# First attention of a four-layer kernel: placing chunk matrices on two engines, level products spread between projections, a shorter first level

## What was changed

- The products of level n are a function `level_products(h, n)`. Those of the first half no longer stand in one row: 0 and 1 come between the memory-gate projections and the key projection of the second half, 2 behind `input_gate(2)`, 3 behind `square_sums(1)`, 4 behind `input_gate(3)`; products 5 to 7 follow as before, behind the wait for `e_u_ready`. `project(1)` is issued in three pieces.
- The banks of the two batch elements are neighbours now (0 and 1, 2 and 3, 4 and 5), and `square_sums(1)` goes to PS[2].
- ScalarE's order in `projections(1)` follows: memory gate first, then keys, gate 2, queries, gate 3. The signal `k2_ready` of the square sums moves from the square to the copy behind it, in both halves.
- ScalarE places spans 64 and 32 (`place_wide`, ahead of `keys_turned`) and two of the four windows (`place_rest`, behind it). VectorE writes six masked products into the windows, span 16 among them (a sixth mask), waits for ScalarE ahead of the fifth, which shares banks with what ScalarE reads, and copies two windows. The outputs wait for both engines (`a_ready`, `a_rest`).
- Level 0 needs no scaled keys, as its factor is 1: product 1 takes the keys as they are, and the factor's first update is a copy. Three operations instead of four. The norm guard of the second half moves from behind level 1 to behind level 3.

```diff
-K_EXPERT = K_MASK + 5 * WIN
+K_EXPERT = K_MASK + 6 * WIN
...
-    for n, h in enumerate(LEVELS[:4]):
+    for n, h in enumerate(LEVELS[:5]):
...
+        PROJ_BANK = ((6, 7, 2, 3), (6, 7, 2, 3))
+        SS_BANK = (0, 2)
...
+        chunks = lambda t: t.rearrange("p (b c) n -> p b c n", b=B)
+
+        def products(bank, at, width):
+
+            pair = psum[:, 0:6, :].rearrange("p (q b) n -> p b q n", b=B)
+            return pair[:, :, bank, at:at + CH * width].rearrange("p b (c w) -> p b c w", w=width)
...
                 def keys():
                     act.wait_ge(proj_ps, 4 * h + 3)
-                    a(nc.scalar.activation(T1[:, cs], PS[2][:, :], ACT.Square), k2_ready)
-                    nc.scalar.copy(Kt[:, cs], PS[2][:, :])
+                    ps = PS[PROJ_BANK[h][2]]
+                    nc.scalar.activation(T1[:, cs], ps[:, :], ACT.Square)
+                    a(nc.scalar.copy(Kt[:, cs], ps[:, :]), k2_ready)
+
+                def queries():
                     act.wait_ge(proj_ps, 4 * h + 4)
-                    a(nc.scalar.activation(Rt[:, cs], PS[3][:, :], ACT.Copy, scale=SCALE), proj_ready)
+                    a(nc.scalar.activation(Rt[:, cs], PS[PROJ_BANK[h][3]][:, :], ACT.Copy, scale=SCALE), proj_ready)
 
                 def absolute():
                     act.wait_ge(proj_ps, 4 * h + 1)
@@ -684,11 +696,14 @@
                     signs()
                     a(nc.scalar.activation(dec[:, :], SM[:, S_DEC:S_DEC + C], ACT.Sigmoid), dec_ready)
                     keys()
+                    queries()
                 else:
-                    keys()
-                    gates(range(2, 4))
                     absolute()
                     signs()
+                    keys()
+                    gates(range(2, 3))
+                    queries()
+                    gates(range(3, 4))
...
+            def place_wide(h):
+
+                act.wait_ge(lvl_ps, (len(LEVELS) + 1) * (h + 1))
+                if h:
+                    act.wait_ge(o_ps, NT // 2)
+                for span in (64, 32):
+                    for w in range(P // (2 * span)):
+                        r0 = 2 * span * w
+                        ins = nc.scalar.copy(chunks(AT)[r0:r0 + span, :, :, r0 + span:r0 + 2 * span],
+                                             products(*WIDE[span], span)[r0:r0 + span])
+                    a(ins, wide_placed)
+
+            def place_rest(h):
+                act.wait_ge(windows_ready, h + 1)
+                for w in (2, 3):
+                    r0 = w * WIN
+                    ins = nc.scalar.copy(AT[r0:r0 + WIN, :, r0:r0 + WIN], WN[r0:r0 + WIN])
+                a(ins, a_rest)
...
             log_ss(1)
+            place_wide(0)
             keys_turned(0)
+            place_rest(0)
             exp_log()
             log_q(1)
             key_scale(1)
             gates(range(4, 8))
+            place_wide(1)
             keys_turned(1)
+            place_rest(1)
...
-            def project(h):
-
-                pe.wait_ge(shift_ready, B * (h + 1))
-                if h:
-                    pe.wait_ge(proj_ready, h)
-                else:
-                    pe.wait_ge(a_xnT, C * NG)
-                for w, lo, bank in ((memT_s, 0, 6), (memT_s, M, 7), (inT_s, M, 2), (inT_s, 0, 3)):
+            def project(h, which=range(4)):
+
+                if 0 in which:
+                    pe.wait_ge(shift_ready, B * (h + 1))
+                    if h:
+                        pe.wait_ge(proj_ready, h)
+                    else:
+                        pe.wait_ge(a_xnT, C * NG)
+                for i in which:
+                    w, lo = ((memT_s, 0), (memT_s, M), (inT_s, M), (inT_s, 0))[i]
+                    bank = PROJ_BANK[h][i]
...
             def square_sums(h):
-                pe.wait_ge(hidl_ready, 3 + h)
+                if h == 0:
+                    pe.wait_ge(hidl_ready, 3)
                 pe.wait_ge(k2_ready, h + 1)
-                mm(PS[h][:, :], K[:, K_ONE64:K_ONE64 + P], T1[:, h * HALF:(h + 1) * HALF]).then_inc(ss_ps, 1)
+                mm(PS[SS_BANK[h]][:, :], K[:, K_ONE64:K_ONE64 + P], T1[:, h * HALF:(h + 1) * HALF]).then_inc(ss_ps, 1)
...
+            def level_products(h, n):
+
+                cs = slice(h * HALF, (h + 1) * HALF)
+                span = ([0] + LEVELS)[n]
+                if n == 0:
+                    pe.wait_ge(kfin, h + 1)
+                    kk, qq = Kt[:, cs], Rt[:, cs]
+                else:
+                    pe.wait_ge(lvl_ready, len(LEVELS) * h + n)
+                    kk, qq = KTL[n % 2] if n > 1 else Kt[:, cs], QT[n % 2]
+                for b in range(B):
+                    rows = slice(b * M, (b + 1) * M)
+                    for j in range(CH):
+                        at = j * P
+                        if n <= 4:
+                            for w in range(P // WIN):
+                                w0 = at + w * WIN
+                                o = PS[2 * (n // 4) + b][:, (n % 4) * P + j * WIN:(n % 4) * P + (j + 1) * WIN]
+                                ins = mm(o[w * WIN:(w + 1) * WIN, :],
+                                         kk[rows, w0:w0 + WIN], qq[rows, w0:w0 + WIN])
+                        else:
+                            for w in range(P // (2 * span)):
+                                w0 = at + w * 2 * span
+                                o = PS[2 * WIDE[span][0] + b][:, WIDE[span][1] + j * span:WIDE[span][1] + (j + 1) * span]
+                                ins = mm(o[2 * span * w:2 * span * w + span, :], kk[rows, w0:w0 + span],
+                                         qq[rows, w0 + span:w0 + 2 * span])
+                ins.then_inc(lvl_ps, 1)
+
             input_gate(0)
             input_gate(1)
-            project(1)
-            for m in (2, 3):
-                pe.wait_ge(ch_ready, m - 1)
-                input_gate(m)
+            project(1, range(2))
+            pe.wait_ge(hidl_ready, 4)
+            level_products(0, 0)
+            level_products(0, 1)
+            project(1, range(2, 3))
+            pe.wait_ge(ch_ready, 1)
+            input_gate(2)
+            level_products(0, 2)
+            project(1, range(3, 4))
             square_sums(1)
+            level_products(0, 3)
+            pe.wait_ge(ch_ready, 2)
+            input_gate(3)
             pe.wait_ge(proj_ready, 2)
+            pe.wait_ge(ssm_ready, 2)
             pe.wait_ge(rwdiag_ready, 1)
+            level_products(0, 4)
+            pe.wait_ge(ch_ready, 4)
+            pe.wait_ge(e_u_ready, 2)
+            for n in range(5, len(LEVELS) + 1):
+                level_products(0, n)
+                keep_clock(6, 4)
             for h in range(2):
-                cs = slice(h * HALF, (h + 1) * HALF)
-
-                for n, span in enumerate([0] + LEVELS):
...
-                    ins.then_inc(lvl_ps, 1)
-                    if h == 0 and n == 4:
-                        pe.wait_ge(e_u_ready, 2)
-                    if h == 0 and n >= 4 or h and n >= 2:
-                        keep_clock(6, 4)
-                    if h and n == 1:
-                        keep_clock(6, 22)
+                if h:
+                    pe.wait_ge(a_ready, h)
+                    pe.wait_ge(ch_ready, NT // 2)
+                    for n in range(len(LEVELS) + 1):
+                        level_products(h, n)
+                        if n >= 1:
+                            keep_clock(6, 22 if n == 1 else 4)
 
                 pe.wait_ge(qk_ready, h + 1)
...
-                            pe.wait_ge(wide_placed, h + 1)
+                            pe.wait_ge(wide_placed, 2 * h + 1)
                             keep_clock(5, 12 + 16 * h)
...
+                pe.wait_ge(a_rest, h + 1)
...
-                v(V.tensor_scalar(MAXZ[h], PS[h][:, :], SS_MIN, None, ALU.max), ssm_ready)
+                v(V.tensor_scalar(MAXZ[h], PS[SS_BANK[h]][:, :], SS_MIN, None, ALU.max), ssm_ready)
...
-                V.tensor_tensor(q[:, :, 1, :], blocks(Rt[:, cs])[:, :, 1, :], F[:, :, 1, :], ALU.mult)
-                v(V.tensor_tensor(k[:, :, 0, :], blocks(Kt[:, cs])[:, :, 0, :], R[:, :, 0, :], ALU.mult), lvl_ready)
-                v(V.tensor_tensor(R[:, :, 0, :], R[:, :, 0, :], F[:, :, 1, span - 1:span].to_broadcast(shape), ALU.mult)).settle()
+                ins = V.tensor_tensor(q[:, :, 1, :], blocks(Rt[:, cs])[:, :, 1, :], F[:, :, 1, :], ALU.mult)
+                if n == 0:
+                    v(ins, lvl_ready)
+                    v(V.tensor_copy(R[:, :, 0, :], F[:, :, 1, :])).settle()
+                else:
+                    v(V.tensor_tensor(k[:, :, 0, :], blocks(Kt[:, cs])[:, :, 0, :], R[:, :, 0, :], ALU.mult), lvl_ready)
+                    v(V.tensor_tensor(R[:, :, 0, :], R[:, :, 0, :], F[:, :, 1, span - 1:span].to_broadcast(shape), ALU.mult)).settle()
                 v(V.tensor_tensor(F[:, :, 1, :], F[:, :, 1, :], F[:, :, 0, span - 1:span].to_broadcast(shape), ALU.mult)).settle()
...
-                    if h == 0 and n == 1:
```

(22 more changed lines are left out.)

38 lines of the change are left out of this document (3 added, 35 removed).

## The computation

```
shift = silu(causal_depthwise_conv(x, conv_w, conv_b))          # 4 taps
r, k  = split(shift @ in_proj_w.T)                              # M columns each
u     = sigmoid(x @ ch_gate_w0.T @ ch_gate_w1.T + ch_gate_b1) * x
mg    = shift @ mem_gate_w.T + mem_gate_b
sel, tau = softplus(mg[..., :M]), sigmoid(mg[..., M:])
g     = -sel * tau
k     = k / norm(k) * sel ** tau
def step(S, inp):
    r_t, k_t, u_t, g_t = inp
    S = exp(g_t)[..., None] * S + k_t[..., None] * u_t[:, None, :]
    return S, SCALE * einsum('bm,bmd->bd', r_t, S)
o     = scan(step, S0, (r, k, u, g))
out   = o + shift * residual_weight
```

## The kernel as it stood

| | us |
|---|---|
| median of 3 runs | 594.44 |
| lowest and highest | 591.39 and 597.96 |
| the profiled execution | 594.19 |
| its span, first to last instruction | 592.20 |
| mean granted TensorE clock, of 1 | 0.902 |

### Profiler output for the unedited kernel

The page is one execution under the profiler, slowest core; times in us unless marked ns, Lnnn a source line. Parts: engine busy times, 40 slices in busy tenths (PEclk is TensorE's granted clock), DMA queues, the critical chain, the costliest instruction groups (busy, mean ns, idle before and its releaser), DMA issues.

```text
span 592.2 us, 10524 instructions
## 1 busy us (share of the span) xinstructions
PE 490.8 (83%) x4057; PEld 334.4 (56%) x4057; DVE 361.4 (61%) x826; ACT 250.4 (42%) x471; POOL 244.9 (41%) x164
## 2 busy tenths in 40 slices
PE   1869789899899799796954508999999999999992
PEld 1423455556345355443523506888787878788882
DVE  5996668986568979878898732534434252615220
ACT  1896613012646464562413303534435262525330
POOL 4101103340414242332373771284665738393822
PEclk9997779769989899897885658999999999999997
DMA  8000000334500000000711327281817264461322
GB/s 267 1 1 1 3 1 2 105 126 171 173 8 1 0 2 2 0 1 0 247 40 51 125 85 230 76 213 23 229 60 171 86 145 139 92 167 20 37 25 31
DMA packets 37383, 46.71 MB, mean 79 GB/s; under 512 B 3041, under 2 KB 33378, under 8 KB 37346
## 3 DMA queue, kind: packets, MB, share of 16 engines
q1 hardware_dynamic: 30050, 36.70, 19.6%
q0 software_dynamic: 7296, 9.51, 8.6%
HBM read 28.62 MB, written 17.58 MB: 78 GB/s over the span
## 4 chain that ended last, share of the span: by engine, by line
PE 60%; DVE 22%; ACT 6%; issue 4%; POOL 4%; DMA 2%; SPq 0%; DVEq 0%; POOLq 0%
PE psum L884 56%; POOL xdisp L524 3%; DVE arena L1535 3%; PE psum L1066 1%; PE psum L1239 1%; DVE arena L1530 1%; DVE XNB L374 1%; DVE arena L1532 1%; PE psum L912 1%; DVE st L1292 1%; DVE arena L1542 1%; DVE arena L1540 1%; DVE XNC L374 1%; DVE arena L1426 1%; DMA X<-in_x 1%
## 5 line engine op out<-in xcount | busy, mean ns | idle before, releaser
L884 PE MATMUL psum<-arena 128*128 128x256 f16 (+6 forms) x2680 | 253.3, 265 | 10.5 <-DVE arena L1424 3.8
L884 PEld LDWEIGHTS psum<-arena 128*128 128x128 f16 (+5 forms) x2680 | 190.9, 107 | 60.3 <-issue 10.6
L1742 DVE SCALAR_TENSOR_TENSOR arena<-psum,arena 128x320 f16<-128x320 f32 x128 | 62.9, 491 | 140.4 <-ACT arena L862 140.1
L550 POOL TENSOR_TENSOR arena<-arena 128x2048 f16<-128x2048 f32 x14 | 63.0, 4519 | 77.5 <-DVE arena L1753 77.5
L862 ACT ACTIVATE arena<-psum 128x320 f16<-128x320 f32 x128 | 56.0, 437 | 40.9 <-PE psum L884 37.4
L559 POOL DMA_INDIRECT out<-arena x40 | 62.3, 1558 | 23.3 <-ACT arena L871 13.7
L871 ACT ACTIVATE arena<-psum,arena 128x256 f32<-128x256 f32 x40 | 19.0, 474 | 84.4 <-PE psum L884 84.4
L491 POOL TENSOR_TENSOR arena<-arena 128x512 f16<-128x512 f32 (+1 forms) x24 | 28.0, 1172 | 56.1 <-ACT arena L748 56.1
L524 POOL DMA_INDIRECT xdisp<-arena x32 | 36.0, 1126 | 23.3 <-DVE arena L1644 14.6
L884 PE MATMUL psum<-w1H 128*128 128x256 f16 x130 | 23.8, 349 | 17.2 <-POOL ones L523 17.2
L884 PE MATMUL psum<-downQ,arena 128*128 128x256 f16 x192 | 29.9, 308 | 7.5 <-DVE X L1564 5.5
(11 more groups left out here) (209 smaller groups left out, 841.6 us busy)
## 6 DMA issues: line engine op xcount, KB each, us to landing
arena<-in_w SPq DMA_DIRECT2D x16, 1024.0 KB, 5.5
xdisp<-ZR SPq DMA_DIRECT2D x40, 130.0 KB, 2.1
arena<-xdisp SPq DMA_DIRECT2D x7, 650.0 KB, 5.4
X<-in_x SPq DMA_DIRECT2D x4, 512.0 KB, 6.4
out<-X SPq DMA_DIRECT2D x4, 512.0 KB, 6.8
WST<-in_downT SPq DMA_DIRECT2D x1, 768.0 KB, 4.7
WST<-in_wqkv SPq DMA_DIRECT2D x1, 768.0 KB, 4.3
WST<-in_gateT SPq DMA_DIRECT2D x1, 704.0 KB, 6.0
```

The source lines that it names most:

```text
L550: g(nc.gpsimd.tensor_tensor(lo[:, par], stage, hi[:, par], ALU.subtract), done)
L884: return nc.tensor.matmul(o, l, r, start=start, stop=stop)
L1742: v(V.scalar_tensor_tensor(FL[:, f, us], PS[2 + 2 * (f % 2) + u][:, 0:CW], 0.0, FH[:, f, us], ALU.max, ALU.subtract), fl_ready)
```

## Timing with the edit

Change in run time: -1.0%.

The changed kernel takes 588.98 us, the median of five runs (585.07 to 590.25), against 596.4 for the kernel before beside it: a ratio of 0.9896, 95% interval 0.9861 to 0.993, so 0.7 to 1.4% faster. The forecast of 586.2 against 594.44 was a ratio of 0.9861. Its mechanisms are found again; several of its terms have the wrong size.

The account below looks back on a forecast made before the run. TensorE (60% of the span) and VectorE (22%) were taken to bound the kernel in turn. From 594.19 us, −6.5 up to the second output and −1.45 for level 0 gave −7.95: 586.2 us, range 581.5 to 590.5.

Parts of the forecast that it names:

- Start, +0.5: First square sums: signal moves behind the copy, so TensorE starts at about 43.05 instead of 42.58; larger constants cost nothing.
- Products between projections, stops to nothing: First half, products 0 to 4: large matmuls between levels remove TensorE's stops of 1.92 and 1.44 us, 3.36 together.
- The new wait, 2.0: Ahead of product 5, first half: TensorE stands 2.0 us until ScalarE's exponential, with signals at 67.75.
- Clock fall after it, 7.9 us long: TensorE's clock falls 1.1 us after it resumes ahead of product 5 and stays low for 7.9 us.
- low up to the second output: Rival, 0.15: clock falls as TensorE resumes, stays low 10 us or more; second output at 86.1, kernel 591.5 us.
- Products 5 to 7, 2.5 at full clock: Last products of the first half: 5.02 us at 1.2 GHz, about 2.5 at full clock; last ends at 71.7.
- Old idle and second fall, part of −6.5: First half: idle of 2.01 us and slow stretch go; 4.80 us before the second output's end become 3.07.
- Placing: First half: VectorE needs about 3.35 instead of 6.3 us; ScalarE's wide copies take 1.3 and are hidden.
- Fillers next late: First half: TensorE's twelve fillers end last, at 77.8; the third state product starts there instead of at 82.59.
- Level 0, −1.45: Second half: one of four VectorE operations goes beside GpSimd, saving 1.45 us, ends 0.42 and 1.48.
- Second half, 0: Faster placing gains 0, as 28 fillers still precede the third state product; a better clock could give up to 3.4.
- The rival that ended slower: Rival, 0.04: first slow stretch does not end at 53.2, clock stays at 1.2 GHz through the second output; +9.7, 603.9 us.

Follow-up runs that it names:

- the filled wait: The changed kernel with 16 filler products put into TensorE's idle wait of 1.99 us ahead of product 5: 587.12 us, 0.9857 of the kernel before.
- the second profile of after: The changed kernel run once more with no edit, beside the follow-up experiments: 587.6 us, 0.9867 of the kernel before; the profiled span is 586.20 us.
- the run with twelve: The changed kernel with 12 filler products instead of 28 between the state products of the second half: 583.7 us, 0.98 of the kernel before.

## Afterwards

### Why the prediction was right, and where it missed

- *Start, +0.5.* The signal cost that: TensorE's idle time ahead of the square sums went from 4.03 to 4.50 us. The later start of 44.09 instead of 42.58 has another 1.05 us, the rows' arrival, which differs by as much between executions of one kernel. Constants at nothing: right, by the kernel before with the larger load.
- *Products between projections, stops to nothing.* Right: one gapless row of 23.42 us, though its pieces were put at 22.70. In a row again, the first stop is back with 2.04; the second of that run is another.
- *The new wait, 2.0.* Measured 1.99, ended by the exponential at 69.40 as forecast: with that wait taken out, product 5 follows product 4 directly.
- *Clock fall after it, 7.9 us long.* The fall is right, and the filled wait bears out its cause. The length is the term that was mis-sized, as a single number: the table has 3.5 to 13.75 where the wait stands, and 7.9 in no profile. In four of six the clock is low for 10 us and more from about product 5 on, as the rival "low up to the second output", given 0.15, had it (second output forecast at 86.1, found at 85.24 in the second profile of after). By the forecast's own sign, a low clock elsewhere than from 69 to 77, those four speak against it.
- *Products 5 to 7, 2.5 at full clock.* Too low: they take 3.12 with the wait filled, at full clock, against 5.02 at 1.2 GHz. Small products did not take half the time at twice the clock.
- *Old idle and second fall, part of −6.5.* The forecast shortened the 4.80 us ahead of the second output to 3.07 because a second fall would go. Two of three profiles of the kernel before have no such fall, so this 1.7 us is there against one shape of it alone. Against the profile before the −6.5 became −6.08 and −2.19, against that with the larger constants −4.08 and −0.19; part of each is the later start.
- *Placing.* VectorE 3.3 against 3.35 forecast; wide copies 1.22 against 1.3, hidden ahead of the transposes, as said.
- *Fillers next late.* Right in the second half (a wait of 2.94), and in the first half where the clock was low long (2.98). In the first profile of after the fillers end at 78.28 there and VectorE's state at 78.15, together.
- *Level 0, −1.45.* Measured 5.15 to 3.54, −1.6. The operation behind it did not give it back.
- *Second half, 0.* 0.90 in one profile, 0.68 in the other, as a shorter stretch of low clock let the 28 fillers end sooner (3.97 us against 4.77 in the earlier trace rows). The term of 0 had the place of the bound right, which the run with twelve shows, and the clock of what binds wrong.
- *Sum.* −7.95 was forecast for the kernel; the two comparisons give 6.2 and 7.9 us at 594.44. Taken back one at a time, the placing, level 0 and the spread products cost 0.8, 4.4 and 2.1 us, together about the gain, though level 0 had 1.45 in the forecast. That the sum came so near is in part luck. From the start of TensorE's square sums to the second output the profiles give a gain of 1.2 to 7.6 us, by the pair that is taken, where the forecast had 7.0 (−6.5 and the later start); the second half gave 0.7 to 0.9 that was put at 0, and what lies behind the fifteenth output another 0.9 and 1.6 us in the two pairs of the table, which no run explains. The rival that ended slower, a first slow stretch without end, did not come: it ended at 54.25 and 55.0.

### What to carry to other kernels

When an engine is relieved, look at what was put in to bridge its slowness: fillers sized for the old wait become the next bound, and the gain comes only when they are cut, by as much as the new wait allows. Every idle stretch of about 2 us on TensorE that is shown here was followed by half clock, for 3.5 to 20.5 us, and how long differed from one execution to the next. Work such a term out at both ends, and take several profiles of the kernel before as well as of the kernel after: a stop that one profile shows may be gone in the next. Filling or removing the gap pays only if nothing else ends last behind it.

### What the runs showed of the hardware

The window copies of the second half, two small copies of VectorE, took 0.58, 1.75 to 1.80, 3.38 or 4.71 us, by what GpSimd had just started. In the kernel without the wait they come a few hundredths of a microsecond behind a conversion on GpSimd. VectorE, then ScalarE making copies of the same shape at the same time, then GpSimd:

```profile
114.77 4.71 DVE L1511 COPY arena<-arena 32x256 f32<-32x256 f32 x2
```

```profile
114.77 0.81 ACT L735 COPY arena<-arena 32x256 f32<-32x256 f32 x2 [0.84 <-DVE arena L1508]
```

```profile
114.69 1.46 POOL L492 CAST qkvH<-WST 128x1536 f16<-128x1536 f32 x1 [4.15 <-DMA WST<-in_wqkv]
116.24 3.09 POOL L493 TENSOR_TENSOR qkvL<-WST,qkvH 128x1536 f16<-128x1536 f32 x1
```

The copies end at 116.29 and 119.48, some 0.14 us behind the end of GpSimd's first and second instruction (116.15 and 119.33), as if each waited for one whole instruction of GpSimd; ScalarE's two keep their 0.81. With two fillers in the first half the second half came sooner, and VectorE's copies were ahead of GpSimd's conversion (115.28):

```profile
114.72 0.58 DVE L1512 COPY arena<-arena 32x256 f32<-32x256 f32 x2
```

The Trainium skill (SBUF — State Buffer, section "Who interferes with whom") says that where the two contend, whoever issues first holds the ports that VectorE and GpSimd share for its whole instruction and the other is blocked until it ends, and that ScalarE waits for nobody; the trace agrees with both. So a gain of a microsecond ahead of this point can come back as a loss of three on VectorE: without the wait its state was ready at 120.59, later than the 119.10 of after, although its second half had begun sooner. Here the 28 fillers ended at the same time and hid most of it.

The other is the 20.5 us of half clock after one idle stretch of 2.33 us: the row has TensorE busy for all of them.
